# The feature products of a pipeline slot moved from its end to directly behind its phase matmuls

## What was changed

In every slot `kv` or `out` of the slot before moves from the end of the list to directly behind the phases, ahead of the product tiles; the two transposes `turned` move to stand behind it. `W(0,0)` to `W(0,3)` move up by one slot (from slots 13 and 14 to 12 and 13), and `V(0,1)` goes from slot 12 to 14. In the list of the tail, `out(10)` is gone from its start, since the list of the loop now has it ahead of the cut at `V(0,0)`. The two lists below set the order of the loop and of the tail; the first batch takes slots 0 to 2 from a list of its own, which is unchanged, and the rest from the loop's.

```diff
     after = {
-        11: [Q(1, 1), sin(11), cos(11), norm(1, 0), norm(1, 1), V(0, 0), out(10)],
-        12: [Q(1, 2), sin(12), cos(12), V(0, 1), out(11)],
-        13: [Q(1, 3), sin(13), cos(13), W(0, 0), W(0, 1), out(12)],
-        14: [K(0, 0), sin(14), cos(14), W(0, 2), W(0, 3), stats(0), out(13)],
-        15: [K(0, 1), sin(15), cos(15), V(0, 2), norm(0, 0), out(14), norm(0, 1)],
-        0: [K(0, 2), sin(0), cos(0), V(0, 3), out(15)],
-        1: [K(0, 3), sin(1), cos(1), V(1, 0), kv(0)],
-        2: [K(1, 0), sin(2), cos(2), V(1, 1), kv(1)],
-        3: [K(1, 1), sin(3), cos(3), V(1, 2), kv(2)],
-        4: [K(1, 2), sin(4), cos(4), V(1, 3), kv(3)],
-        5: [K(1, 3), sin(5), cos(5), W(1, 0), kv(4)],
-        6: [Q(0, 0), sin(6), cos(6), W(1, 1), kv(5)],
-        7: [Q(0, 1), sin(7), cos(7), save(0), W(1, 2), kv(6)],
-        8: [Q(0, 2), sin(8), cos(8), turned(0), kv(7), save(1)],
-        9: [Q(0, 3), sin(9), cos(9), W(1, 3), turned(1), out(8)],
-        10: [Q(1, 0), sin(10), cos(10), stats(1), out(9)],
+        11: [out(10), Q(1, 1), sin(11), cos(11), norm(1, 0), norm(1, 1), V(0, 0)],
+        12: [out(11), Q(1, 2), sin(12), cos(12), W(0, 0)],
+        13: [out(12), Q(1, 3), sin(13), cos(13), W(0, 1), W(0, 2), W(0, 3)],
+        14: [out(13), K(0, 0), sin(14), cos(14), V(0, 1), stats(0)],
+        15: [out(14), K(0, 1), sin(15), cos(15), V(0, 2), norm(0, 0), norm(0, 1)],
+        0: [out(15), K(0, 2), sin(0), cos(0), V(0, 3)],
+        1: [kv(0), K(0, 3), sin(1), cos(1), V(1, 0)],
+        2: [kv(1), K(1, 0), sin(2), cos(2), V(1, 1)],
+        3: [kv(2), K(1, 1), sin(3), cos(3), V(1, 2)],
+        4: [kv(3), K(1, 2), sin(4), cos(4), V(1, 3)],
+        5: [kv(4), K(1, 3), sin(5), cos(5), W(1, 0)],
+        6: [kv(5), Q(0, 0), sin(6), cos(6), W(1, 1)],
+        7: [kv(6), Q(0, 1), sin(7), cos(7), save(0), W(1, 2)],
+        8: [kv(7), turned(0), Q(0, 2), sin(8), cos(8), save(1)],
+        9: [out(8), turned(1), Q(0, 3), sin(9), cos(9), W(1, 3)],
+        10: [out(9), Q(1, 0), sin(10), cos(10), stats(1)],
     }
...
     after = {
-        12: [Q(1, 2), sin(12), cos(12), out(11)],
-        13: [Q(1, 3), sin(13), cos(13), W(0, 0), out(12)],
-        14: [sin(14), cos(14), W(0, 1), W(0, 2), wf(0), out(13)],
-        15: [sin(15), cos(15), W(0, 3), stats(0), wf(1), out(14), wf(2), out(15), wf(3), norm(0, 0), norm(0, 1), ("ends",), W(1, 0),
+        12: [out(11), Q(1, 2), sin(12), cos(12), W(0, 0)],
+        13: [out(12), Q(1, 3), sin(13), cos(13), W(0, 1), W(0, 2), W(0, 3)],
+        14: [out(13), sin(14), cos(14), stats(0), wf(0)],
+        15: [out(14), sin(15), cos(15), wf(1), wf(2), out(15), wf(3), norm(0, 0), norm(0, 1), ("ends",), W(1, 0),
              ("repeats",), ("context",), W(1, 1), W(1, 2), ("table",), W(1, 3), stats(1), ("parts",), norm(1, 0), norm(1, 1)],
     }
-    tail = [out(10)]
+    tail = []
```

## The computation

```python
def _fourier_kernel(x, proj_mat):                       # x: batch, tokens, 16 heads, 32
    p = jnp.einsum('blhd,dm->blhm', x, proj_mat) / math.sqrt(D_HEAD)     # 128 phases a head
    return jnp.concatenate([jnp.cos(p), jnp.sin(p)], axis=-1) / math.sqrt(D_KMAP)
q = (x @ Wq.T + bq).reshape(Bv, Lv, N_HEAD, D_HEAD)
k = (x @ Wk.T + bk).reshape(Bv, Lv, N_HEAD, D_HEAD)
v = (x @ Wv.T + bv).reshape(Bv, Lv, N_HEAD, D_HEAD)
q_prime = _fourier_kernel(q, proj_mat)
k_prime = _fourier_kernel(k, proj_mat)
kv = jnp.einsum('blhm,blhd->bhmd', k_prime, v)
out = jnp.einsum('blhm,bhmd->blhd', q_prime, kv)
return out.reshape(Bv, Lv, D_MODEL) @ Wo.T + bo
...
x = _layernorm(x + _L0_attn_ref(x, ...), axis=-1)
x = _layernorm(x + _L0_xattn_ref(x, ctx_2048, ...), axis=-1)    # second part of the kernel
x = _layernorm(x + _L0_ffn_ref(x, ...), axis=-1)                # second part of the kernel
```

## Where the time went without the edit

| what | value |
|---|---|
| time, median of 3 runs | 1600.58 us (1599.41 to 1600.62) |
| profiled execution: time, span | 1599.73 us, 1597.6 us |
| TensorE (PE) busy over the span | 1556.7 us (97%) |
| VectorE (DVE) busy | 1187.7 us (74%) |
| ScalarE (ACT) busy | 1116.2 us (70%) |
| GpSimd (POOL) busy | 710.3 us (44%) |
| PE busy from 430 to 560 us | 129.77 of 130 us, granted clock 1.00 |
| ACT and DVE busy from 430 to 560 us | 98.23 and 92.89 of 130 us |

### Its profile

One profiled execution on the slowest core, in us unless ns is written; L12 is line 12 of the kernel. 1 busy time (PEld: TensorE's weight loads), 2 busy tenths in 40 slices (PEclk: granted clock), 3 DMA queues, 4 the chain that ended last, 5 costly groups with the idle time before them and its releaser, 6 DMA issues. The chain is left out here.

```text
span 1597.6 us, 29767 instructions
## 1 busy us (share of the span) xinstructions
PE 1556.7 (97%) x11196; PEld 1117.7 (70%) x11196; DVE 1187.7 (74%) x1849; ACT 1116.2 (70%) x1450; POOL 710.3 (44%) x634
## 2 busy tenths in 40 slices
PE   9999999999999999999999999998799999999996
PEld 7756766776676677667667766754578887878884
DVE  6677677668757766875876687898687777777776
ACT  5797777778768777966877787787256565665664
POOL 5133024104402410440341052563288888898885
PEclk9999999999999999999999999999999999999998
DMA  5101002202200220220022022002612222222211
GB/s 176 54 27 59 23 1 81 80 2 79 76 6 2 80 80 1 80 80 2 2 80 80 1 81 80 28 27 65 157 60 86 87 76 77 75 92 71 79 41 66
DMA packets 49224, 95.77 MB, mean 60 GB/s; under 512 B 3600, under 2 KB 3920, under 8 KB 49104
## 3 DMA queue, kind: packets, MB, share of 16 engines
q1 hardware_dynamic: 39680, 75.89, 15.4%
q10 hardware_dynamic: 9424, 18.09, 3.1%
HBM read 60.38 MB, written 33.59 MB: 59 GB/s over the span
## 5 line engine op out<-in xcount | busy, mean ns | idle before, releaser
L822 DVE SCALAR_TENSOR_TENSOR feat<-feat,phases 128x1024 f32<-128x1024 f32 x256 | 301.0, 1217 | 176.8 <-ACT feat L711 176.7
L711 ACT ACTIVATE feat<-phases 128x1024 f32<-128x1024 f32 x256 | 248.3, 1023 | 108.9 <-PE phases L554 96.1
L718 ACT ACTIVATE feat<-feat 128x1024 f32<-128x1024 f32 x256 | 266.6, 1059 | 29.8 <-DVE feat L822 25.3
L724 ACT ACTIVATE feat<-feat 128x1024 f32<-128x1024 f32 x256 | 258.2, 1050 | 36.6 <-DVE feat L829 36.6
L404 POOL TENSOR_TENSOR xt_hi<-xt_raw,singles 128x512 fp32r<-128x512 f32 x60 | 67.1, 1150 | 474.9 <-PE bank L546 452.8
L829 DVE TENSOR_SCALAR feat<-feat 128x1024 int32<-128x1024 int32 x256 | 195.4, 792 | 15.6 <-ACT feat L718 15.6
L426 POOL TENSOR_TENSOR res<-res,bo_all 128x512 f32<-128x512 f32 x60 | 71.5, 1215 | 184.3 <-DMA res<-x 184.2
L646 PE MATMUL kv_sum<-feat,kv_cols 128*32 128x512 f32 x1024 | 124.2, 603 | 0.0
L620 PE MATMUL kv_sum<-feat,v 128*32 128x256 f32 x2048 | 123.8, 382 | 0.0
L1336 ACT ACTIVATE xs<-xs,shift,rstd 128x512 f32<-128x512 f32 x96 | 71.5, 807 | 63.6 <-POOL shift L1199 63.5
L544 PE MATMUL bank<-xt_hi,wq_hi 128*128 128x512 f32 x256 | 107.1, 419 | 0.0
(11 more groups left out here) (228 smaller groups left out, 3615.5 us busy)
## 6 DMA issues: line engine op xcount, KB each, us to landing
normed<-res SPq DMA_DIRECT2D x32, 513.0 KB, 4.6
xt_raw<-xT SPq DMA_DIRECT2D x15, 1024.0 KB, 6.8
res<-x SPq DMA_DIRECT2D x30, 512.0 KB, 4.3
xs<-normed SPq DMA_DIRECT2D x24, 513.0 KB, 3.8
out<-xs ACTq DMA_DIRECT2D x24, 512.0 KB, 2.8
feat<-normed SPq DMA_DIRECT2D x8, 513.0 KB, 3.9
out<-feat ACTq DMA_DIRECT2D x8, 512.0 KB, 2.8
xt_raw<-ctx SPq DMA_DIRECT2D x8, 256.0 KB, 3.5
```

What stands on the lines that cost most here:

```text
L711: act.activation(feat[2 * (w % 2) + p][:, 0, :], phases[:, 2 * p:2 * p + 2, :].rearrange("p h n -> p (h n)"), ACT.Identity, bias=ROUND).th ...
L718: act.activation(f[:, 1, :], f[:, 0, :], ACT.Sin, scale=-TWO_PI).then_inc(sin_done, 1)
L724: act.activation(f[:, 0, :], f[:, 0, :], ACT.Sin, scale=-TWO_PI, bias=HALF_PI).then_inc(feat_ready, 1)
L822: dve.scalar_tensor_tensor(f[:, 0, :], f[:, 0, :], ROUND, phases[:, 2 * p:2 * p + 2, :].rearrange("p h n -> p (h n)"), ALU.subtract, ALU.s ...
```

## On the chip

Run time went up by 10.3%.

| | before | after |
|---|---|---|
| time, median | 1600.36 us (4 runs) | 1764.63 us (4 runs, 1762.17 to 1764.83) |
| ratio, 95% interval | | 1.1031 [1.1018, 1.1045] |
| span of the profiled execution | 1597.6 us | 1762.6 us |
| mean granted clock of TensorE (share of full speed) | 0.994 | 0.963 |

A forecast was written before the change was run, and what follows sets the result against it. The prediction took TensorE to bound the kernel where the change acts. It added 102 us for eight batches to 1600.6 us, with the second part unchanged, giving 1703 us, slower, with a range of 1675 to 1726 us.

The forecast's parts named there:

- The loop: Query slots 6 to 12: sums, query tile, conversion, sines, cosines, then next sums; about 9.6 us with the wake-up of TensorE.
- 12.8 us a batch: Slots 6 to 12: seven times 9.6 plus 1.0 gives 68.2 us, against 55.45 us before.
- 10.1 us: Slots 8 and 9: transposes, about 0.5 us each, stand inside the chain of about 9.6 us.
- eight equal batches: Whole loop over batches: the loss of about 12.8 us taken for each of eight batches, 102 us.
- Key slots: Slots without a conversion on ScalarE ahead of the sines: taken as nearly even, 0 to 1 us a batch.
- The other side: Features arrive in time, only joints count: 0.1 us saved in each of 128 slots, 1588 us; chance of faster 0.05.

## Review

### Why the direction was right and the size wrong

**The main cause, as forecast.** The changed kernel took 1764.6 us against 1600.4 us because, in the slots that make a query tile, the sums or outputs now stand ahead of that tile on TensorE. ScalarE converts the tile before it makes the sines and cosines, so these come late, and the next sums or outputs wait for them. TensorE waited 125.2 us for cosines, where it had no such wait before. With the move made in the query slots alone, and the tiles of values and of the output projection in their old places, the kernel took 1752.5 us; with the move in the key slots alone, and those tiles moved, 1624.5 us.

**The loop was right, and carries at least about half of the loss.** The prediction saw a closed chain: sums, query tile, its conversion on ScalarE, sines, cosines, next sums, about 9.6 us against 8.67 us of work in a full slot. Measured were 9.45 us. With the conversion placed between sines and cosines, and every matmul in the order of the changed kernel, full slots were back at 8.67 us and the kernel took 1676.0 us: the place of the conversion is worth 89 of the 164 us. With the query tile ahead of the sums or outputs again, except in slot 12, it took 1657.6 us, 107 us less; but there the features of a slot are also wanted one tile later, so this figure is not of the loop alone. The 89 us are not its whole share either. In that run the sines have left the chain, but tile, conversion and cosines still form one: in a slot with a single tile 8.27 us passed from the sums to the next output, and the output waited 2.08 us. Both runs also have a wait that the changed kernel has not: 10.1 us with the conversion moved and 20.1 us with the tile moved, for a bank that is held until the low part of the query tile is made. How much of the remaining 75 and 57 us belongs to the shorter chain, to this bank and to the first and last batch was not separated.

**The missed step, first: the clock.** The sum priced the matmuls behind a wait as if the wait changed nothing: 12.8 us a batch. A middle batch lost 17.2 us. Most of the difference is the granted clock of TensorE, which the prediction left out. Over the whole kernel the same matmuls kept TensorE busy 46.5 us longer. After 3.94 us of idle time the output of a slot took 3.64 us instead of 1.92, and the transposes behind it 1.12 instead of 0.66. The table by stretches shows the granted clock (columns: the stretch, its length, busy time of each engine with counts, granted clock, DMA):

```profile
553.24:562.69 9.45, 8.71 (x91) 6.35 (x90) 5.78 (x7) 6.30 (x8) 0.00 (x0) 1.00 0.01 2
569.80:574.70 4.90, 0.97 (x13) 0.50 (x13) 2.74 (x4) 4.79 (x6) 0.00 (x0) 0.82 0.00 0
574.70:580.14 5.44, 5.44 (x23) 2.30 (x24) 3.46 (x4) 2.10 (x3) 0.00 (x0) 0.54 0.00 0
```

In the full slot the clock is 1.00; in the stretch in which TensorE is busy 0.97 of 4.90 us it starts to fall, and over the output, the transposes and the start of the query tile it is 0.54, close to the lower level of 1.2 GHz. With 14 surplus matmuls in each of two such stretches the kernel took 1733.4 us, 31 us less, and a middle batch 4.0 us less: nearly the whole excess of 4.4 us. It then lost 13.2 us, where 12.8 were forecast. The Trainium skill, "TensorE: Matmul & The Clock Gate", section "What's actually happening", names the two states, idle at 1.2 GHz and busy at 2.4 GHz; the rows agree. The 1.7 us that this output takes longer stand inside the chain, so that they delay the next conversion as well and hold up the next slot too: from one output to the next 12.93 us passed (574.70 to 587.63) where 10.1 us were forecast. About 0.5 us of this step is not the clock: the second cosine waited for VectorE (see the last section).

**The missed step, second: eight equal batches.** The sum multiplied one middle batch by eight. In the first batch the output projections (W) are left out, since there is no batch before it; its slots 6 to 9 are single-tile slots of 6.0 to 6.6 us, shorter than the chain by 3 us or more each, and in the changed kernel they took 8.4, 12.1, 11.5 and 12.7 us. The clock fell here too: it was 0.66 from 80 to 90 us, and the sums there took 3.64 us, as the row below shows. The first batch lost 32.3 us, not 12.8. From the last batch on 28.1 us were lost, 5.7 of them in slot 5, a key slot. There the sums of slot 4 now come directly behind the phases and wait 3.0 us for the last value tile, because VectorE works through a weight of the second part (L790 to L799) before it takes that tile; the sums then took 3.64 us instead of 1.93. The two rows, from the timeline of PE after:

```profile
82.57 3.64 PE L620 MATMUL kv_sum<-feat,v 128*32 128x256 f32 x32 [3.45 <-ACT feat L724]
...
1161.16 3.64 PE L620 MATMUL kv_sum<-feat,v 128*32 128x256 f32 x32 [2.96 <-DVE v L852]
```

Together 6 x 4.4 in the middle batches, 32.3 - 12.8 = 19.5 in the first and 28.1 - 12.8 = 15.3 from the last on, and the 1.2 us at the start, come to about 62 us, by which 1703 us was too low.

**Key slots.** They were taken as nearly even, 0 to 1 us a batch. In the middle batches that held (8.67 us after as before in full slots); in the last batch it did not, as above.

**The other side.** The prediction's strongest case for a faster kernel was 0.1 us saved at each joint between kinds of matmuls. In key slots, where no wait hides it, a full slot took 8.67 us before and after: the joints gave nothing.

### What to carry to other kernels

Before a consumer is moved up on a saturated in-order engine, follow its producer through all engines until the chain closes, and compare the length of that loop with the work of the *shortest* slot, in the first and last iteration too, not of the usual one. A step in a list moves on every engine that walks it: here the place of one 0.69 us conversion in ScalarE's order was worth 89 us. Where the forecast has TensorE idle again and again, add a term for a lower clock: here the outputs behind 3.7 to 3.9 us of idle time took up to 3.64 us instead of 1.92.

### What the runs showed of the hardware

Surplus matmuls made the kernel faster: 28 a batch, each about 0.23 us, took 31 us off the total. They filled stretches behind which the outputs had taken up to 3.64 us, and these were back at 1.92 us.

Shorter waits had either outcome. Behind 1.63 us of idle time the output took 1.92 us. In the run with the conversion between sines and cosines the same output of three middle batches, behind practically the same idle time, took 3.61, 1.92 and 3.14 us:

```profile
239.38 3.61 PE L646 MATMUL kv_sum<-feat,kv_cols 128*32 128x512 f32 x16 [2.07 <-ACT feat L724]
...
384.46 1.92 PE L646 MATMUL kv_sum<-feat,kv_cols 128*32 128x512 f32 x16 [2.08 <-ACT feat L724]
...
529.05 3.14 PE L646 MATMUL kv_sum<-feat,kv_cols 128*32 128x512 f32 x16 [2.08 <-ACT feat L724]
```

So the length of a single wait did not decide alone; what else did is not shown.

VectorE's absolute values of a slot (L829, two instructions of 128x1024) took 1.29 us in the kernel before where GpSimd was idle, and 2.87 us in the slot where GpSimd split a tile of x, as rows of the timeline show:

```profile
447.87 1.29 DVE L829 TENSOR_SCALAR feat<-feat 128x1024 int32<-128x1024 int32 x2
...
504.77 4.49 POOL L404 TENSOR_TENSOR xt_hi<-xt_raw,singles 128x512 fp32r<-128x512 f32 x4 [65.35 <-PE bank L546]
506.94 2.87 DVE L829 TENSOR_SCALAR feat<-feat 128x1024 int32<-128x1024 int32 x2
```

The Trainium skill, "SBUF — State Buffer", section "Who interferes with whom", says that VectorE in its modes of two ports and GpSimd contend for a shared pair of ports, which the one that issues first holds for its whole instruction. These rows agree with it, though no run here isolates it.

In the changed kernel such a delay stands inside the chain. ScalarE waited for the absolute values of the second half before it made the second cosine, and the output started at 587.63, directly behind that cosine:

```profile
586.52 1.06 ACT L724 ACTIVATE feat<-feat 128x1024 f32<-128x1024 f32 x1 [0.39 <-DVE feat L829]
```
